# Column sums moved ahead of a half product in a graph layer with a data-dependent adjacency

### What does this kernel compute?

```python
# x: (32, 256, 1024), adj: (256, 256), both float32; per sample:
h = relu(layernorm(x))                  # over the 1024 columns
# column means of h -> top 9 columns, the best one dropped: 8 "hub" columns
# A: every node joined with the hubs, symmetric, with ones on the diagonal
g = relu(A/deg @ (h.T @ adj.T + b1))    # layer 1
y = A/deg @ (g @ adj.T + b2)            # layer 2
out = x + y.T
```

### What was edited?

It reorders instructions on three engines; none is added or removed. On TensorE the column sums of samples 2 and 3 go ahead of the second half (k = 1) of the first product of sample 1, tile 1. On GpSimd the gather of sample 2 goes ahead of g_high of sample 1, tile 0. On VectorE the first half of the output of sample 1, tile 1 goes ahead of the two g_low of sample 3.

```diff
-  ("gemm1_k0", 1, 1, 0), ("gemm1_k1", 1, 1, 0), ("colsum", 2), ("colsum", 3), ("sums",),
+  ("gemm1_k0", 1, 1, 0), ("colsum", 2), ("colsum", 3), ("gemm1_k1", 1, 1, 0), ("sums",),
...
   set_hubs_f32(0, hubs[0])
+  gather(pool, pool.tensor_copy, hubs[2], 2)
   g_high(1, 0)
-  gather(pool, pool.tensor_copy, hubs[2], 2)
   hubs += [hub_registers(pool, 3)]
...
   output(1, 0)
+  output(1, 1, (0,))
   g_low(3, 0)
   g_low(3, 1)
-  output(1, 1)
+  output(1, 1, (1,))
   output(2, 0)
```

### What does the profiler show before the change?

One profiled execution on the slowest core, in us unless ns is written; L12 is line 12 of the kernel. 1 busy time (PEld: TensorE's weight loads), 2 busy tenths in 40 slices (PEclk: granted clock), 3 DMA queues, 4 the chain that ended last, 5 costly groups with the idle time before them and its releaser, 6 DMA issues.

```text
span 69.8 us, 1206 instructions; the slowest of 8 cores (68.7 to 69.8 us)
## 1 busy us (share of the span) xinstructions
PE 60.8 (87%) x306; PEld 30.7 (44%) x306; DVE 53.5 (77%) x155; ACT 46.1 (66%) x91; POOL 35.2 (50%) x107
## 2 busy tenths in 40 slices
PE   1998099999999999999999999997999999999000
PEld 1897084444354243574444444441443444446000
DVE  4766269899997988079988995999999699996200
ACT  0701600793999869959489899999999999300000
POOL 5000000736799799999996087099927925000000
PEclk9999999999999999999999999999999999999999
DMA  0787999997100000000000000000703910999840
GB/s 1 274 147 215 298 324 326 328 321 267 56 0 9 0 0 0 0 0 0 0 9 0 0 0 0 0 0 0 296 14 124 396 80 5 380 375 317 302 132 23
DMA packets 3170, 8.77 MB, mean 126 GB/s; under 512 B 340, under 2 KB 856, under 8 KB 3160
## 3 DMA queue, kind: packets, MB, share of 16 engines
q1 hardware_dynamic: 3008, 8.52, 36.1%
q10 hardware_dynamic: 152, 0.13, 0.6%
HBM read 4.46 MB, written 4.19 MB: 124 GB/s over the span
## 4 chain that ended last, share of the span: by engine, by line
PE 53%; ACT 11%; DMA 10%; issue 8%; DVE 5%; POOL 3%; ACTq 1%; SPq 1%; POOLq 0%; DVEq 0%
PE ps_ring L1239 23%; PE ps_ring L1209 21%; DMA adj_sb<-adj 10%; PE ps_cs L1173 6%; ACT g_f L617 3%; PE ps_ring L1283 2%; ACT fv L569 2%; POOL g_split L490 1%; ACT h_split L590 1%; DVE bq L898 1%; ACT g_f L602 1%; POOL hub_p L336 1%; SPq L349 1%; ACT gt L635 1%; ACT hub_p L672 1%
## 5 line engine op out<-in xcount | busy, mean ns | idle before, releaser
L1239 PE MATMUL ps_ring<-g_split,w_t 128*128 128x512 f16 (+1 forms) x78 | 15.9, 363 | 0.4 <-POOL g_split L490 0.4
L584 ACT ACTIVATE h_f<-x_sb,nmr,rstd 128x1024 f32<-128x1024 f32 x8 | 9.9, 1238 | 2.4 <-DVE nmr L846 1.7
L1239 PEld LDWEIGHTS ps_ring<-g_split,w_t 128*128 128x128 f16 x78 | 7.5, 98 | 8.9 <-issue 1.2
L965 DVE SCALAR_TENSOR_TENSOR h_f<-ps_ring,sc,x_sb 128x512 f32<-128x512 f32 (+1 forms) x16 | 10.6, 706 | 0.8 <-PE ps_ring L1239 0.6
L809 DVE BATCH_NORM_STATS2 stats<-x_sb 128x6 f32<-128x512 f32 x16 | 10.7, 677 | 0.7 <-DMA x_sb<-x 0.6
L1209 PE MATMUL ps_ring<-h_split,w_t 128*128 128x512 f16 x48 | 10.5, 379 | 0.0
L457 POOL TENSOR_TENSOR h_split<-h_f,h_split 128x1024 f16<-128x1024 f32 x4 | 8.4, 2126 | 0.2
L954 DVE SCALAR_TENSOR_TENSOR g_split<-g_f,q,g_split 128x1024 f16<-128x1024 f32 x6 | 7.5, 1276 | 0.7 <-ACT g_split L643 0.7
L617 ACT ACTIVATE g_f<-g_f,bq,sc 128x1024 f32<-128x1024 f32 x6 | 7.4, 1231 | 0.2 <-DVE bq L898 0.2
L1209 PE MATMUL ps_ring<-h_f,w_t 128*128 128x512 f32 x16 | 7.4, 605 | 0.0
L575 ACT ACTIVATE std<-meanvar,eps_t 128x1 f32<-128x1 f32 x8 | 2.3, 292 | 7.6 <-DVE meanvar L814 7.5
(11 more groups left out here) (123 smaller groups left out, 93.4 us busy)
## 6 DMA issues: line engine op xcount, KB each, us to landing
x_sb<-x SPq DMA_DIRECT2D x7, 512.0 KB, 11.2
out<-h_f SPq DMA_DIRECT2D x6, 512.0 KB, 3.2
out<-h_f SPq DMA_DIRECT2D x3, 256.0 KB, 3.7
x_sb<-x SPq DMA_DIRECT2D x2, 256.0 KB, 3.2
adj_sb<-adj SPq DMA_DIRECT2D x1, 256.0 KB, 6.9
out<-h_f SPq DMA_DIRECT2D x1, 128.0 KB, 3.6
out<-h_f ACTq DMA_DIRECT2D x1, 128.0 KB, 4.1
bias_rows<-b ACTq DMA_DIRECT2D x2, 1.0 KB
```

Source lines behind the costliest of these rows:

```text
L584: nc.scalar.activation(h_f32[:, n, k], x_sb[:, n, k], ACT.Relu, bias=nmr[:, n, k:k + 1], scale=rstd[:, n, k:k + 1], accum_out=h_sum[:, k, ...
L965: V.scalar_tensor_tensor(result[:, n, m, cols], place(n, m, cols), sc2[:, m:m + 1], x_sb[:, n, m, cols], ALU.mult, ALU.add).then_inc(s_o[n ...
L1239: ins = MM(place(n, m, cols), w[:, m * P:(m + 1) * P], src[:, cols], start=z == 0, stop=z == len(terms) - 1)
```

### How long did it take before?

| what | value |
|---|---|
| device time, median of 3 | 71.28 us (70.99 to 71.62) |
| the profiled execution's own time | 71.73 us |
| its span, slowest core (core 4) | 69.8 us (cores: 68.7 to 69.8) |
| TensorE matmul busy | 60.8 us, 87% |
| VectorE busy | 53.5 us, 77% |
| ScalarE busy | 46.1 us, 66% |
| GpSimd busy | 35.2 us, 50% |
| granted TensorE clock, by core | 0.988 to 1.000 |

### What was expected?

TensorE was taken to bound the kernel; a new wait of +0.3 us and the closed hole of -0.4 us summed to -0.1 us, 71.28 to about 71.2 us, with 70.8 to 71.6 us in 8 of 10 cases.

### Did it help?

Run time went down by 0.93%.

| what | before | changed |
|---|---|---|
| device time, median of 11 runs | 71.38 us (70.99 to 71.86) | 70.79 us (70.64 to 70.96) |
| ratio | | 0.9907, 95% interval 0.9884 to 0.993 |
| span, slowest core | 69.8 us | 68.8 us |
| spans of all cores | 68.7 to 69.8 us | 67.4 to 68.8 us |
| TensorE, VectorE, ScalarE, GpSimd busy, us | 60.8, 53.5, 46.1, 35.2 | 61.8, 54.3, 46.0, 35.4 |

The change makes the kernel 0.59 us faster, nearly 1%. The forecast was 0.1 us.

What follows compares the result with a forecast made beforehand.

Steps and rivals of the forecast that it cites:

- off the path: VectorE's half output taken forward: fills a wait for ScalarE, no gain, since TensorE runs its last 10.55 us unbroken.
- The old hole: TensorE ahead of the second sample's second product, waiting for GpSimd's hub columns: 0.40 us, forecast to go.
- The new hole: TensorE at the moved column sums, waiting for the last tile of h: about 0.3 us lost.
- +0.3 - 0.4 = -0.1: TensorE's sum: 0.3 us lost to the new wait, the 0.40 us hole won, 71.28 to about 71.2.
- the feared delay by the later g_high: Strongest way to slower: g_high behind the gather delays g_low and hub columns; old hole grows some 0.4 us: 72.0.
- the hub columns of sample 1 written 0.5 us sooner: GpSimd's write into g_split: start from 47.52 to about 47.0, done near 48.1, ready before TensorE arrives at 48.6.
- The credit that the prediction gave to the gather: Gather of sample 2 ahead of g_high, with ranking some 0.65 us earlier, brings sample 1's hub columns to about 47.0.
- The gain cannot pass 0.4 us: Whole kernel: the change can only win the one 0.40 us hole; faster by over 1% has 4%.

### Why was the prediction wrong?

The forecast was 71.2 us, 0.1 under before; 70.79 us came out, 0.59 under (ratio 0.9907), just below the range.

**Main cause of the outcome.** Two gains of about equal size that add. The column sums moved ahead of the half product shorten TensorE's way to its last block by 0.35 us, alone as in the whole change (29.77 to 29.41 us). The half output (the first half of the output of sample 1, tile 1, taken forward into a wait of VectorE) lets three stores (that tile's and those of sample 2) leave 0.7 us earlier relative to TensorE's last block, and the execution ends 0.2 to 0.5 us sooner after VectorE's last output. With the half output alone the time was 71.53 against 71.77 us; with column sums and gather but not the half output, 71.49 against 71.77; with both, 71.13 against 71.84 on a second chip. The first two ratios have intervals that just reach 1; the mean core span over the same timed runs fell by 0.30 and 0.40 us, each known to about 0.1, and by 0.69 with both.

**The step that failed.** The prediction said that the half output "is off the path, since TensorE runs through its last 10.55 us without a hole". The premise held: TensorE has no hole there in any run, and VectorE's last output ends 11.07 us after the block's start in every kernel, moved or not. The conclusion did not. The execution does not end with that output but 4.80 us after it, once the last stores have landed and the engines have closed, and the prediction's sum had no term for this stretch. In it the DMA engines still have stores to move. Before, they were at a share of 1.04 (mean of the cores) in the two microseconds around the last outputs; in the changed kernel at 0.73, and the time from last output to end fell to 4.31 us. When the whole change was run with two stores held until about their old time, VectorE's outputs staying early, the share was 1.05 again, the stretch from the last block to the end went back from 15.38 to 16.05 us, and the time was 71.40 against 71.77 us: a gain of 0.37 us in place of 0.59 and 0.71. The mean core span fell by 0.44 us, as it did without the half output (0.40). So it is the departure of the stores, not the output operations, that counts.

By which path it counts stays open. With the half output forward and its stores free the last store landed 14.84 to 15.13 us behind the start of TensorE's last block, without it 15.21 to 15.45, which fits stores that wait behind others. But with the two stores held it landed at 14.97, and the tail was long all the same, because VectorE's closing instruction came up to 1.0 us behind SyncE's, which waits for the stores. The profile does not name what VectorE waited for. The chain that the profile printed for the kernel before ends with the last output; the store that the prediction read behind it is not in it, nor are the 4.80 us. The Trainium skill, "DMA: Bandwidth & Descriptors", section "Latency and other measured facts", says that the fixed part of a transfer is mostly the memory's answer and gets smaller with lighter load; the half-tile stores here, 3.7 us from issue to landing before and 3.0 after, agree in direction. The runs do not part that from waiting in the queue.

**The old hole: right, sized too small.** It closed. The prediction took the 0.40 us that the profile prints as the price of the hole ahead of the second product of sample 1. From the start of the 12 matmuls before it to its own start it was 48.72 - 43.00 = 5.72 us before and is 48.24 - 43.09 = 5.15 us now: the hole cost 0.57 us. In an unbroken run of matmuls the next group starts about 0.16 us before the modelled end of the one before (43.09 + 5.31 = 48.40 against 48.24), so the printed idle time leaves out that much.

**The new hole: right, sized a little too small.** The prediction said 0.3 us for TensorE's new wait for the last tile of h. The stretch around it grew by 0.38 us on the mean, 0.10 and 0.20 on two cores and 0.43 to 0.48 on the others. The cores whose h was ready in time paid least.

**A wait that was not seen.** The second product of sample 0 very probably waited for its hub columns too, without a hole being printed on TensorE. Before, the columns were set at 41.06 us and the product started at 41.21; the two stretches around that start lost another 0.09 and 0.07 us when the columns came 0.8 us ahead of it. The profile names no releaser, but the first weight load of the product followed the columns by 0.11 to 0.12 us on every core before, and by 0.5 to 0.7 us with the change. Before, with 0.39 us of idle ahead of it:

```profile
38.10 2.69 PEld L1209 LDWEIGHTS ps_ring<-h_split,w_t 128*128 128x128 f16 x13
41.18 0.30 PEld L1239 LDWEIGHTS ps_cs<-g_f,w_t 128*128 128x128 f32 x2 [0.39 <-issue]
```

With the change, with none printed:

```profile
37.92 3.12 PEld L1210 LDWEIGHTS ps_ring<-h_split,w_t 128*128 128x128 f16 x15
41.16 0.41 PEld L1240 LDWEIGHTS ps_cs<-g_f,w_t 128*128 128x128 f32 x2
```

The Trainium skill, "TensorE: Matmul & The Clock Gate", section "Step-by-step: what each phase is for", says that a weight load is pulled ahead of matmuls in flight. These rows agree, for a wait that is met early enough: with the change the load starts 0.21 us ahead of its own matmul (41.16 and 41.37), before only 0.03 us (41.18 and 41.21).

TensorE's sum was thus +0.38 - 0.63 - 0.09 = -0.34 us where I had +0.3 - 0.4 = -0.1.

**Right, but by a smaller margin.** The old hole closes and the new one opens where forecast, and the feared delay by the later g_high did not come. The prediction had the hub columns of sample 1 written 0.5 us sooner and TensorE arriving 0.5 us behind them. Counted from the start of the half product they came 0.38 us sooner, and TensorE started 0.17 us behind them, where a start that waits for them follows by 0.15. On one core it still waited: 5.24 us from start to start in place of 5.15. So the hub columns were only just in time. The credit that the prediction gave to the gather was not due: with column sums alone the hole is gone as well, and the whole change without the gather took 70.93 us beside 71.13 with it, within their intervals.

"The gain cannot pass 0.4 us" took the printed hole of one engine as a bound for the whole kernel. It did not hold for the hole itself, which cost 0.57 us, nor for the time after the last output.

### What carries over to other kernels?

An operation whose result is stored is off the path only if its store is: when stores are still under way at the end, look at the DMA share in the last microseconds and ask which store could have left earlier, even if no engine's last operation moves. Look also at what stands between the last landing and the end of the span. Price a hole on TensorE from start to start, against an unbroken stretch of the same shape, not by the printed idle time. And a wait that is met 0.15 us before its use can cost something too (here probably 0.16 us), even if no idle time is shown.

### What did the runs show of the hardware?

The time from the last output's end to the end of the execution, 4.80 us before, gets shorter by 0.2 to 0.5 us when three stores of 512 KB, the first of them some 6.5 us ahead of that output's end, leave 0.7 us earlier. A core's stores ran at 354 to 387 GB/s over the four microseconds of the burst, with all eight cores at work. By an estimate from this, one such store occupies the DMA engines for about 1.4 us (524,288 bytes over 380 GB/s), about as long as VectorE takes for a whole tile of output (1.39 us for two halves), so that a queue that starts late would hardly catch up before the end. Beside this, the tail is the least steady part of the span: over the eight cores of one execution it ranges by 0.4 to 1.1 us, while TensorE's stretch of the kernel before is the same on all within 0.02 us. A part of it is not the stores': from the last landing to the end of the span there passed 0.4 to 0.7 us on the mean of most kernels, and 1.09 us in the one with two stores held.
